# The lower halves of lora_B are split off on GpSimd in place of VectorE

## What was changed

GpSimd runs the four subtractions, after the sums in `rowsum` (by which it has masked the first four session weights) and ahead of its loop of gathers. It reads the same sources and writes the same tiles; VectorE goes from unpack(3) straight to A_lo(0). The waits of TensorE and SyncE on these blocks stay as they are.

```diff
+            def lB_lo(m):
+                rows = slice(m * P, (m + 1) * P)
+                pool.wait_ge(s_lBhi, m + 1)
+                nc.gpsimd.tensor_tensor(lBs[:, 1, :, rows].rearrange("p j (a r) -> p j a r", r=RK),
+                                        lB_raw[m].rearrange("p a j r -> p j a r"),
+                                        lBs[:, 0, :, rows].rearrange("p j (a r) -> p j a r", r=RK).bitcast(F32),
+                                        ALU.subtract).then_inc(s_lBlo, 1)
+
+            for m in range(KC):
+                lB_lo(m)
...
-            def lB_lo(m):
-                rows = slice(m * P, (m + 1) * P)
-                dve.wait_ge(s_lBhi, m + 1)
-                lo_of(lBs[:, 1, :, rows].rearrange("p j (a r) -> p j a r", r=RK),
-                      lB_raw[m].rearrange("p a j r -> p j a r"),
-                      lBs[:, 0, :, rows].rearrange("p j (a r) -> p j a r", r=RK)).then_inc(s_lBlo, 1)
...
             unpack(3).then_inc(s_deq, 1)
-            for m in range(KC):
-                lB_lo(m)
             A_lo(0)
```

## The program it belongs to

```python
# L1_cond: base weight plus a LoRA term
result = jnp.einsum('bsd,od->bso', x, base_weight) + base_bias
h = jnp.einsum('bsd,brd->bsr', x, lora_A_w[adapter_ids])
result = result + jnp.einsum('bsr,bor->bso', h, lora_B_w[adapter_ids])
# L1_ffn: next linear layer, then the routed delta
H = jnp.einsum('btd,od->bto', result, W) + b
...
return H + delta
x = x + L1_ffn
```

## The kernel as it stood

| what | value |
|---|---|
| median of three runs | 178.53 us (178.42 to 181.17) |
| the profiled execution's own time | 180.09 us |
| its span | 178.3 us |
| TensorE matmuls busy | 169.6 us (95%) |
| VectorE busy | 134.1 us (75%) |
| ScalarE busy | 70.6 us (40%) |
| GpSimd busy | 69.6 us (39%) |
| chain that ended last | PE 70%, DVE 18%, issue 3%, DMA 3%, ACT 2% |
| granted TensorE clock, mean | 0.988 |

### Profiler output for the unedited kernel

The page is one execution under the profiler, slowest core; times in us unless marked ns, Lnnn a source line. Parts: engine busy times, 40 slices in busy tenths (PEclk is TensorE's granted clock), DMA queues, the critical chain, the costliest instruction groups (busy, mean ns, idle before and its releaser), DMA issues.

```text
span 178.3 us, 3920 instructions
## 1 busy us (share of the span) xinstructions
PE 169.6 (95%) x1269; PEld 117.4 (66%) x1269; DVE 134.1 (75%) x318; ACT 70.6 (40%) x165; POOL 69.6 (39%) x96
## 2 busy tenths in 40 slices
PE   6889999999999989699999999999999999999993
PEld 2758564665666756446675666667779868778881
DVE  4999999976598677467997968868564578866941
ACT  0481764463765464233664356535232401023000
POOL 7567823021354627825552851144042822420000
PEclk9999999999999999969999999999999999999999
DMA  3889950399477513975143256234113264562993
GB/s 109 283 280 230 258 179 7 137 286 324 169 239 244 197 47 96 299 215 157 53 170 105 66 180 177 61 78 161 48 36 130 74 207 166 186 209 104 380 342 115
DMA packets 25677, 30.34 MB, mean 170 GB/s; under 512 B 7466, under 2 KB 16810, under 8 KB 25658
## 3 DMA queue, kind: packets, MB, share of 16 engines
q1 hardware_dynamic: 21392, 18.81, 33.4%
q0 software_dynamic: 3648, 11.08, 19.8%
q10 hardware_dynamic: 618, 0.22, 0.5%
HBM read 19.34 MB, written 6.55 MB: 145 GB/s over the span
## 4 chain that ended last, share of the span: by engine, by line
PE 70%; DVE 18%; issue 3%; DMA 3%; ACT 2%; POOL 1%; ACTq 0%; DVEq 0%; POOLq 0%
PE ps_all L1229 24%; PE ps_all L1178 7%; PE ps_all L1090 7%; PE ps_all L1143 5%; PE ps_all L1203 4%; PE ps_all L1233 4%; PE ps_all L1155 4%; PE ps_all L1182 3%; PE ps_all L1201 3%; DMA WT<-L_dram,idx_l 3%; PE ps_all L1369 2%; DVE xT_all L604 2%; DVE f L604 2%; DVE pid_f L623 1%; ACT xT_all L423 1%
## 5 line engine op out<-in xcount | busy, mean ns | idle before, releaser
L1229 PE MATMUL ps_all<-G,xT_all 128*128 128x512 f32 x192 | 52.5, 406 | 0.0
L1229 PEld LDWEIGHTS ps_all<-G,xT_all 128*128 128x128 f32 x192 | 34.1, 189 | 10.8 <-issue 4.8
L341 POOL DMA_INDIRECT wsel<-in_L_cond_W_sess,idx_w x16 | 16.9, 1057 | 46.2 <-PE ps_all L1143 41.6
L604 DVE TENSOR_TENSOR xT_all<-ps_all,xT_all 128x512 fp32r<-128x512 f32 (+2 forms) x37 | 18.9, 510 | 11.5 <-ACT xT_all L423 10.6
L491 ACT ACTIVATE gel<-ps_all,bsess 128x256 f32<-128x256 f32 x64 | 25.2, 484 | 5.9 <-PE ps_all L1143 5.8
L353 POOL DMA_INDIRECT lz<-L_z_dram,idx_l x16 | 15.8, 987 | 23.9 <-PE ps_all L1216 22.4
L1178 PE MATMUL ps_all<-W,cT 128*128 128x512 f16 x64 | 22.1, 393 | 0.0
L423 ACT ACTIVATE xT_all<-ps_all 128x512 fp32r<-128x512 f32 (+1 forms) x36 | 16.3, 456 | 14.3 <-PE ps_all L1216 8.6
L604 DVE TENSOR_TENSOR x_all<-x_all,ps_all 128x512 f32<-128x512 f32 (+1 forms) x24 | 14.8, 662 | 9.1 <-PE ps_all L1369 6.0
L362 POOL DMA_INDIRECT WT<-L_dram,idx_l x16 | 15.8, 987 | 13.8 <-PE ps_all L1233 10.1
L423 ACT ACTIVATE f<-ps_all 128x512 f16<-128x512 f32 x16 | 9.5, 597 | 23.3 <-PE ps_all L1178 23.3
(11 more groups left out here) (185 smaller groups left out, 267.4 us busy)
## 6 DMA issues: line engine op xcount, KB each, us to landing
out<-x_all SPq DMA_DIRECT2D x15, 256.0 KB, 2.4
x_all<-in_x SPq DMA_DIRECT2D x3, 1024.0 KB, 8.3
az<-AT SPq DMA_DIRECT2D x44, 64.0 KB
Wbs<-AT SPq DMA_DIRECT2D x20, 64.0 KB
x_all<-in_L_ffn_W SPq DMA_DIRECT2D x2, 512.0 KB, 4.4
x_all<-in_L_cond_base_weight SPq DMA_DIRECT2D x4, 256.0 KB, 6.7
x_all<-in_L_cond_lora_B_w SPq DMA_DIRECT2D x4, 256.0 KB, 6.7
x_all<-in_x SPq DMA_DIRECT2D x2, 512.0 KB, 8.0
```

The source lines that it names most:

```text
L341: nc.gpsimd.indirect_dma_start(wsel[:, u, :], None, W_sess.rearrange("s c h -> (s c) h"), bass.IndirectOffsetOnAxis(idx_w[:, t:t + 1], 0)) ...
L604: return nc.vector.tensor_tensor(o, a, bb_, op)
L1229: mm(dst, xT_all[:, t, a * KC + j, :], G[:, c, j, :], start=i == 0, stop=False, skip_group_check=True)
```

## Measured

The kernel now needs 1.8% more time.

The changed kernel took 182.71 us (median of 4 runs, 181.29 to 183.22) against 179.06 us for the kernel before, with the runs beside it counted in (4 runs, 178.42 to 181.17). The ratio is 1.0184, 95% interval 1.0136 to 1.0232: slower, and the interval leaves open whether by more or by less than 2%. The profiled execution took 182.77 us, with a span of 181.0 us.

The account below looks back on a forecast made before the run. The prediction took VectorE's chain, which holds TensorE in the preparation, as the bound: 178.5 us before, plus 3.1 us lost ahead of G_lo, minus 0.2 us gained, gives 181.4 us, range 179.0 to 183.4.

Parts of the forecast that it names:

- taking the four subtractions from VectorE would save little: At lora_B on VectorE, 29.56 us: 2.49 us of work removed, but TensorE lost only 0.22 us behind it, so about 0.2 us gained.
- VectorE would lose 3.1 us ahead of G_lo: In the preparation, GpSimd's four subtractions alternate with VectorE's unpack(2) and time_mask(1), costing VectorE 3.1 us before G_lo.
- its two parts: Ahead of G_lo: at most 3.6 us from turns with subtractions of 1.2 us each, lowered to 3.1 us by turns VectorE wins.
- some turns were expected to fall to VectorE: Ahead of G_lo, VectorE was expected to win some turns against GpSimd, so it loses 3.1 us, not the 3.6 us maximum.
- a cast which had ended together with an iota agrees with that rule: An earlier VectorE cast took 2.52 us, ending with GpSimd's iota; claimed to agree in kind with the skill's full-blocking rule.
- the time would be 181.4 us: Whole kernel: predicted time 181.4 us, range 179.0 to 183.4, with chance 0.36 of being slower by over 2%.
- the start of the sum: Whole kernel: the time before the change, taken as 178.5 us, to which the loss and gain were added.
- the loss would not be made good later: Behind the delay ahead of G_lo: nothing takes back the 3.1 us, as TensorE is busy 95% of the span.

## Afterwards

### Why the range held, and where the sum was off

The main cause of the slower time is that GpSimd's four subtractions of 128x512 and VectorE's instructions of that time took turns at SBUF. Three instructions of the unpacking of the int4 weights grew from 0.46, 0.69 and 0.42 us to 1.51, 1.67 and 1.37 us, which put all that follows on VectorE's chain 3.12 us later. With the same four subtractions only added to the kernel before, and no compute engine waiting for them, those three took 1.51, 1.67 and 1.36 us and the kernel 182.16 us; with the subtractions on GpSimd but 7.6 us later (and two loads in another order) the three were short again and the kernel took 179.18 us against 179.22 us for the kernel before. The second cause is TensorE's granted clock, which cost up to 1.63 us more behind the wait that this delay made.

Point by point. G_lo stands for the lower halves of G, which VectorE makes behind the unpacking; z_columns for the matmuls of TensorE that need the first two of them; L(0) for the first product on TensorE that needs the moved subtractions.

- That taking the four subtractions from VectorE would save little, because TensorE waited only 0.22 us for them, was right: z_columns began 3.10 us late and ran 1.63 us longer, yet L(0) began only 37.70 - 33.40 = 4.30 us late. So about 0.4 us came back, where 0.2 was forecast.
- That VectorE would lose 3.1 us ahead of G_lo was right at 3.12 us, but its two parts were off and made up for each other, so that the close agreement is partly luck. A subtraction was put at 1.2 us; it took 1.49 us in the collision (5.97 / 4) and 1.25 us nearly alone (4.98 / 4). And some turns were expected to fall to VectorE; in fact three of its instructions waited in turn, about 1 us apiece, and only the fourth subtraction ran mostly beside make_c(0), which was not held up. By the Trainium skill, "SBUF — State Buffer", section "Who interferes with whom", a VectorE instruction with two SBUF inputs contends with a GpSimd instruction that reads SBUF and not with one that only writes it. The trace agrees: two tensor_tensors kept 0.69 and 0.42 us beside an iota and took 1.67 and 1.37 us beside subtractions.
- That a cast which had ended together with an iota agrees with that rule holds only for the full blocking, and not for its condition: the cast has one source, and an iota reads nothing. It is the case of the tensor_scalar, which has one SBUF source too and took 1.51 us in place of 0.46 beside the subtractions and 3.07 us beside an iota. The forecast had counted the tensor_scalar among the instructions held up, so its sum did not suffer.
- That the time would be 181.4 us was 1.3 us under the median of 182.71. Of this, 0.5 us is the start of the sum: it was 178.5 us, the median of three runs, and with a fourth run it is 179.06. Set against each other, the forecast rise was 2.9 us and the measured one 3.65 us. The term that was missing is TensorE's clock. The sum let TensorE wait about 3 us more and go on as fast as before; in the profiled execution it was granted 0.50 of full between 30 and 33 us, the 1.2 GHz level, after a stretch of 4 us in which it was busy for 1.58 us, and z_columns took 5.21 us in place of 3.58: 1.63 us. The one execution whose mean clock was 1.000 took 181.29 us; the three at 0.991 took 182.65 to 183.22 us. With 17 matmuls whose result nobody reads put into TensorE's wait, z_columns took 3.58 us again and the median was 181.23 us.
- That the loss would not be made good later, TensorE being busy 95% of the span, holds for the 2.7 us of the delay itself (4.30 - 1.63). The spans of the two profiled executions differ by just that, 2.7 us, and not by the 4.25 us that stood between them at 78 us, because the execution before had a fall of the clock of its own at 76 us (0.50), which the one after had not.

What stays open is what decides whether the clock falls in one execution, and what a fall costs in the end. With two iotas in place of the subtractions TensorE waited 2.14 us at the same point and kept 1.00 in the profiled execution, while the kernel with the added subtractions, after a wait of 2.47 us, was granted 0.55 between 29 and 35 us. The mean clock of an execution does not settle its time: with the two iotas one execution took 180.92 us at 1.000 and another 180.93 us at 0.989, and of the 13 runs of the kernel before five were at 0.99 and took 179.09 to 179.53 us, against 178.27 to 179.49 us for the eight at 1.00.

### What to carry to other kernels

Work handed from VectorE to an idle GpSimd is not free for VectorE: put GpSimd's SBUF-to-SBUF instructions beside VectorE instructions that read PSUM (make_c(0) kept its 0.75 us), or at a time when VectorE waits, and first look at what VectorE does in exactly those microseconds. One SBUF source in place of two is no protection: the tensor_scalar grew from 0.46 to 1.51 us. Look for the loss in the durations of VectorE's instructions, since the profile books it as busy time (VectorE's rose from 134.1 to 134.6 us with 2.49 us of work taken away). And a wait put into a TensorE chain can cost half as much again through the granted clock, here 1.63 us behind a delay of 3.10 us; read the clock of the stretch behind the wait.

### What was not expected of the hardware

- The turns were nearly regular: the subtractions ended at 23.61, 25.04, 26.70 and 28.11 us, and the three VectorE instructions between them at 23.89, 25.59 and 26.99 us, so that VectorE lost 1.05, 0.98 and 0.95 us.
- GpSimd need not read SBUF to hold VectorE up: the cast of the kernel before had hinted at it, and a tensor_scalar of int32 from SBUF to SBUF took 3.07 us in place of 0.46 beside an iota of about 3.05 us (6.10 / 2), while tensor_tensors beside the second iota lost nothing.
- Four subtractions took 5.97 us against VectorE and 4.98 us mostly alone; GpSimd lost 1 us in the turns, VectorE 3.1 us.
